# First batch's features_a ahead of its features_b, another order in the load queue, and a store a tile at the end

## The chip, the cores and the metric

The kernel runs on one core of a Trainium2 chip. The time is device microseconds of one execution; three runs of the kernel before took 345.2, 345.32 and 345.74 us, median 345.32. The profile is of one further execution.

## The reference

x is (16, 512, 256) and adj (16, 512, 512), both float32. For each of the 16 batches:

```python
Xw = X @ Wv + bv
sj = Xw @ aw[:d, 0]
si = Xw @ aw[d:, 0]
e = leaky_relu(sj[:, None, :] + si[:, :, None] + ab[0], 0.2)
alpha = A * exp(e)
transition = alpha / (sum(alpha, -1, keepdims=True) + 1e-12)
H, Xk = 0, X
for k in range(3):
    H = H + Xk @ Wk[k] + bk[k]
    Xk = einsum('bij,bjd->bid', transition, Xk)
out = layernorm(X + relu(H))
```

The kernel folds aw into Wv (two dot products a row, columns SJ and SI of the weights) and uses that the hops may be applied to X @ Wk instead of X: hop 1 is transition @ (X W2), to which X W1 is added, hop 2 is transition on that, to which X W0 is added.

## The kernel before

**Work of one batch.** A batch has four row tiles of 128. Each product is done three times (high times high, high times low, low times high), since every operand is split into an fp32r high part and the rest. `features_b` multiplies x by W0 and the two folded columns (258 columns, 6 products a tile), `features_a` by W2 and W1 (512 columns, 6 products a tile). Both write the four banks `feat_ps`, one a tile. `keep_xw0` (VectorE, L706) takes features_b out; `high_g2` (ScalarE, L550 and L551) and `low_g2` (VectorE, L720) take features_a out. `spread_si` (four transposes, L419) turns the si column into rows for the first three batches; later ones go through DRAM (`si_nodes`, L318 and L325).

**Alpha.** For each of four sources j: `leaky` (L565) and `exponential` (L571) on ScalarE, `turn_adj` (a transpose of adj, L695) and `make_alpha` (L728) on VectorE or GpSimd, `high_alpha` (L733 on VectorE, L575 on ScalarE), `low_alpha` on GpSimd (L929). `hop1` (L434 to L436) of source j waits for its low_alpha, `hop2` (L450 to L454) for hop 1 taken out by `leave_hop1` (L740 to L745).

**Order.** Each engine runs one list of instructions, written out by hand, with semaphores between the engines; nothing is scheduled at run time. All loads stand in one queue of SyncE, in the order they are written. The main loop does, for a batch b: hop 1 of b, `features_a` of b + 1, hop 2 of b with `features_b` of b + 2 (b + 3 later) between its tiles.

**The start.** SyncE loads x of batch 0 by four DMAs of 32 partitions (`load_res`, L297), Wv, W0, W2 and W1, adj of batch 0, x of batch 1, and then the blocks for later batches. aw comes as one row on ScalarE's queue and is spread over the partitions by a product (`spread_aw`, L461) and a copy. TensorE runs warm-up products (L476), `spread_aw`, more warm-ups, transposes x of batch 0 (`turn_natural`, L409), sums the biases (`sum_bias`, L466 and L468), runs three more warm-ups, and then

```python
for t in range(NT):
    features_b(FIRST, t)
spread_si(FIRST)
for t in range(NT):
    features_a(FIRST, t)          # turn_natural(SECOND) behind t == 1
begin_hop1()                      # features_b(SECOND, j), then hop 1 of source j into three banks
```

**The end.** The last batch's four tiles are measured on VectorE; mean and deviation come from GpSimd, a power of two columns at a time (L947). ScalarE scales tiles 0 and 1, VectorE tiles 2 and 3 (L845). The stores are eight DMAs of 32 partitions and two tiles each, four on SyncE's and four on ScalarE's queue (L275). The kernel ends when SyncE has seen all of them land.

Of the kernel before, what the change touches and what calls it, by code (L numbers as in the profile page):

```python
# [5 lines left out]
ALU = mybir.AluOpType  # L6
ACT = mybir.ActivationFunctionType
F32 = mybir.dt.float32
# [6 lines left out]
WARM_UPS = (6, 4, 3)  # L15
# [39 lines left out]
def gnn_resnorm(nc, x, adj, Wv, bv, aw, ab, Wk, bk, out):  # L55
# [21 lines left out]
    with ExitStack() as ctx:  # L77
# [26 lines left out]
        aw_sb = sb("aw_sb", [1, 2 * D])  # L104
# [58 lines left out]
        aw_spread = sem("aw_spread")  # L163
        aw_kept = sem("aw_kept")
# [10 lines left out]
        wa_split = sem("wa_split")  # L175
        natural_turned = sem("natural_turned")
        x_loaded = [sem(f"x_loaded{s}") for s in range(2)]
        res_loaded = [sem(f"res_loaded{s}") for s in range(2)]
# [55 lines left out]
        aw_ps = si_ps[:, :]  # L234
# [51 lines left out]
        def _(sp):  # L286
# [79 lines left out]
            sp.wait_ge(stored[1], 16 * NQ * (B // 2 + 1))  # L366
# [3 lines left out]
        def _(pe):  # L370
            def split_product(ps, c0, c1, n, t):

                for dt in range(DT):
                    if t == 0:
                        pe.wait_ge(xt_split, DT * n.at + dt + 1)
                        if n == FIRST and c0 == WA:
                            pe.wait_ge(w0_split, dt + 1)
                    xh = xt_high[:, slot3(n), dt, t * P:(t + 1) * P]
                    xl = xt_low[:, slot3(n), dt, t * P:(t + 1) * P]
                    pe.matmul(ps, xh, w_high[:, dt, c0:c1], start=(dt == 0), stop=False)  # L380
                    pe.matmul(ps, xh, w_low[:, dt, c0:c1], start=False, stop=False)  # L381
                    mm = pe.matmul(ps, xl, w_high[:, dt, c0:c1], start=False, stop=(dt == DT - 1))  # L382
                return mm

            def features_b(n, t):
                if n == SECOND or n == THIRD:
                    pe.wait_ge(g2_out, tile_of(batch(n.at - 1), t))
                if n == FOURTH:
                    pe.wait_ge(xw0_kept, tile_of(THIRD, t))
                if n.at > FOURTH.at:  # L390
                    pe.wait_ge(g2_out, tile_of(batch(n.at - 2), t))
                split_product(feat_ps[:, t, 0:WB], WA, WA + WB, n, t).then_inc(featB_done, 1)

            def features_a(n, t):
                if n.at < THIRD.at:
                    pe.wait_ge(xw0_kept, tile_of(n, t))
                elif n != LAST:
                    pe.wait_ge(xw0_kept, tile_of(batch(n.at + 1), t))
                else:
                    pe.wait_ge(g2_out, tile_of(batch(n.at - 1), t))  # L400
                split_product(feat_ps[:, t, 0:WA], 0, WA, n, t).then_inc(featA_done, 1)

            def turn_natural(n):

                pe.wait_ge(res_loaded[n.slot], 16 * NQ)
                after(pe, xt_split, DT * n.at)
                for dt in range(DT):
                    for t in range(NT):
                        mm = pe.transpose(natural_bank(dt)[:, t * P:(t + 1) * P], x_res[:, n.slot, t, dt::DT],  # L409
                                          ident[:, :])  # L410
                    mm.then_inc(natural_turned, 1)
# [46 lines left out]
            def spread_aw():  # L458
                pe.wait_ge(bias_ones_made, 1)
                pe.wait_ge(aw_loaded, 16)  # L460
                pe.matmul(aw_ps, ones[0:1, :], aw_sb[:, :], start=True, stop=True).then_inc(aw_spread, 1)  # L461

            def sum_bias():
# [48 lines left out]
            spread_aw()  # L512
            warm_up(WARM_UPS[1])
# [3 lines left out]
            warm_up(WARM_UPS[2])  # L517
# [16 lines left out]
        def _(act):  # L534
# [100 lines left out]
            act.dma_start(aw_sb[:, :], aw.rearrange("e o -> o e")).then_inc(aw_loaded, 16)  # L635
            act.dma_start(bv_sb[:, :], bv.rearrange("(o e) -> o e", o=1)).then_inc(bv_loaded, 16)
            act.dma_start(ab_col[:, :], ab.partition_broadcast(P)).then_inc(ab_loaded, 16)
            act.preload_act_table(ACT.Exp)
            act.wait_ge(aw_spread, 1)
            act.copy(aw_row[:, :, :].rearrange("p m e -> p (m e)"), aw_ps).then_inc(aw_kept, 1)  # L640
            high_x(FIRST, 0)
            high_x(FIRST, 1)
            act.wait_ge(w0_loaded, 16)
            for dt in range(DT):
                act.copy(w_high[:, dt, WA:WA + D], w_raw[:, dt, WA:WA + D]).then_inc(w0_high_made, 1)
            act.wait_ge(dots_made, 2 * DT)
            act.copy(w_high[:, :, WA + D:], w_raw[:, :, WA + D:]).then_inc(folded_high_made, 1)
            act.wait_ge(bias_summed, 1)
            act.copy(bv_row[:, :], bv_ps).then_inc(bv_kept, 1)
            act.copy(bias_row[:, 0:D], bias_ps).then_inc(bias_sum_kept, 1)  # L650
            act.wait_ge(wa_loaded, 2 * 16)
            act.copy(w_high[:, :, 0:WA], w_raw[:, :, 0:WA]).then_inc(wa_high_made, 1)
            leaky(FIRST, 0)
            exponential(FIRST, 0)
            leaky(FIRST, 1)
            exponential(FIRST, 1)
            high_g2(FIRST, 0)
            high_x(SECOND, 0)
            high_x(SECOND, 1)
            high_g2(FIRST, 1)  # L660
            leaky(FIRST, 2)
            exponential(FIRST, 2)
            high_g2(FIRST, 2)
            leaky(FIRST, 3)
            exponential(FIRST, 3)
            high_g2(FIRST, 3)
# [7 lines left out]
            store_last(act, 1, slice(0, EARLY))  # L674
            act.wait_ge(last_normalised, NT - EARLY)
            store_last(act, 1, slice(EARLY, NT))
# [3 lines left out]
        def _(dve):  # L680
# [81 lines left out]
            def add_residual(b, t):  # L762

                if t == 0:
                    after(dve, stored[b.slot], 16 * NQ * b.pair)
                    dve.wait_ge(res_loaded[b.slot], 16 * NQ * (b.pair + 1))
# [57 lines left out]
            def finish_last():  # L824
# [15 lines left out]
                dve.wait_ge(stats_made, NT)  # L840
                gather_moments(LAST, range(EARLY, NT))

                dve.wait_ge(inv_std_made, LAST.at + 2)
                for t in range(EARLY, NT):
                    dve.tensor_scalar(y[:, LAST.slot, t, :], y[:, LAST.slot, t, :],  # L845
# [5 lines left out]

            dve.wait_ge(wv_loaded, 16)
            dve.wait_ge(aw_kept, 1)
            for half, column in enumerate((WA + SJ, WA + SI)):
                for dt in range(DT):
# [4 lines left out]
            low_x(FIRST, 0)  # L860
            low_x(FIRST, 1)
            dve.wait_ge(folded_high_made, 1)
            dve.tensor_tensor(w_low[:, :, WA + D:], w_raw[:, :, WA + D:], w_high[:, :, WA + D:].bitcast(F32),
                              ALU.subtract).then_inc(folded_split, 1)

# [11 lines left out]
            dve.wait_ge(bias_sum_kept, 1)  # L877
            for t in range(NT):
                keep_xw0(FIRST, t)
# [7 lines left out]
            low_x(SECOND, 0)  # L887
            low_x(SECOND, 1)
            low_g2(FIRST, 0)
            low_g2(FIRST, 1)  # L890
# [4 lines left out]
            low_g2(FIRST, 2)  # L895
            low_g2(FIRST, 3)
# [10 lines left out]
        def _(pool):  # L907
# [55 lines left out]
            def iteration(b, n=None, x=None, last=None):  # L963
# [25 lines left out]
            pool.dma_start(bk_rows[:, :], bk).then_inc(bk_loaded, 16)  # L989
# [10 lines left out]

            for dt in range(DT):
# [3 lines left out]
            pool.wait_ge(wa_high_made, 1)  # L1005
            pool.tensor_tensor(w_low[:, :, 0:WA], w_raw[:, :, 0:WA], w_high[:, :, 0:WA].bitcast(F32),
                               ALU.subtract).then_inc(wa_split, 1)
# [29 lines left out]
```

## Time and profile before

| | |
|---|---|
| median of three runs | 345.32 us |
| the profiled execution | 346.31 us, span 344.5 us |
| TensorE busy | 335.0 us (97% of the span) |
| VectorE, ScalarE, GpSimd busy | 274.4, 256.9, 245.2 us |
| DMA | 45.83 MB, mean 133 GB/s |
| granted TensorE clock, mean | 0.994 |

Busy shares are of one execution. The span runs from the first instruction to the last; the profiled execution took 1.8 us more. The profile's clock line shows nine tenths or more in all slices but the last, also in the first microseconds, where the spacing of the products is twice that of later ones; there the spacing is what to read.

### The profile page before, as it was taken

The page shows a single profiled execution, that of the slowest core. Times are in us where ns is not written, and L with a number is a line of the kernel's source. Part 1 is how long each engine was busy: PE and PEld are TensorE (multiplying, and loading weights), DVE is VectorE, ACT ScalarE, POOL GpSimd, SP SyncE. Part 2 cuts the span into 40 slices and gives each one's busy share as a digit, 9 for nine tenths or more (in the row PEclk, how much of TensorE's full clock was granted, in tenths as well). Part 3 has the DMA queues.
Part 4 walks back from the last instruction along what each step waited for, and adds up shares of the span by engine and source line. Part 5 has one row for each costly group of instructions (what it writes and reads, how often), then busy time and mean ns, then how long its engine had stood idle before and what let it go on. Part 6 is the DMA issues. An engine that isn't in the chain of part 4 may idle for free.

```text
span 344.5 us, 6868 instructions
## 1 busy us (share of the span) xinstructions
PE 335.0 (97%) x2351; PEld 311.3 (90%) x2351; DVE 274.4 (80%) x689; ACT 256.9 (75%) x603; POOL 245.2 (71%) x280
## 2 busy tenths in 40 slices
PE   8999999999999999999999999999999999999992
PEld 4879899898999999898999989899998989999992
DVE  1588899597987979798897979889797967877675
ACT  2485948769697896969689696968969695979741
POOL 2426786967779596877959687786959775686822
PEclk9999999999999999999999999999999999999997
DMA  7999935897658488776848767684737573222204
GB/s 199 196 184 186 151 66 136 127 197 124 155 133 145 127 139 192 122 169 136 146 126 146 171 122 185 132 163 118 138 95 124 141 127 100 88 61 67 61 3 122
DMA packets 85162, 45.83 MB, mean 133 GB/s; under 512 B 33411, under 2 KB 83335, under 8 KB 85128
## 3 DMA queue, kind: packets, MB, share of 16 engines
q1 hardware_dynamic: 84628, 45.13, 64.5%
q8 instruction: 18, 0.29, 0.4%
q10 hardware_dynamic: 468, 0.27, 0.2%
q14 instruction: 16, 0.13, 0.2%
q0 software_dynamic: 32, 0.00, 0.0%
HBM read 36.97 MB, written 8.42 MB: 132 GB/s over the span
## 4 chain that ended last, share of the span: by engine, by line
PE 94%; DVE 4%; issue 1%; POOLq 0%; POOL 0%; DVEq 0%
PE feat_ps L380 13%; PE feat_ps L381 13%; PE feat_ps L382 13%; PE hop_ps L434 8%; PE hop_ps L436 8%; PE hop_ps L435 8%; PE hop_ps L451 8%; PE hop_ps L454 8%; PE hop_ps L450 8%; PE feat_ps L476 2%; PE hop_ps L409 1%; DVE h L758 1%; PE si_ps L461 1%; DVE at L695 1%; DVE y L768 1%
## 5 line engine op out<-in xcount | busy, mean ns | idle before, releaser
L929 POOL TENSOR_TENSOR alpha_low<-expo,alpha_high 128x512 fp32r<-128x512 f32 x64 | 85.4, 1358 | 8.6 <-DVE alpha_high L733 8.6
L380 PE MATMUL feat_ps<-w_high,xt_high 128*128 128x512 f32 (+1 forms) x256 | 87.5, 342 | 0.3 <-DVE xw L706 0.2
L381 PE MATMUL feat_ps<-w_low,xt_high 128*128 128x512 f32 (+1 forms) x256 | 87.3, 341 | 0.0
L382 PE MATMUL feat_ps<-w_high,xt_low 128*128 128x512 f32 (+1 forms) x256 | 87.3, 341 | 0.0
L434 PE MATMUL hop_ps<-g_high,alpha_high 128*128 128x258 f32 x256 | 72.7, 284 | 0.4 <-DVE g L745 0.4
L436 PE MATMUL hop_ps<-g_high,alpha_low 128*128 128x258 f32 x256 | 72.4, 283 | 0.0
L435 PE MATMUL hop_ps<-g_low,alpha_high 128*128 128x256 f32 x256 | 72.0, 281 | 0.0
L916 POOL TENSOR_TENSOR g_low<-g,g_high 128x256 fp32r<-128x256 f32 x60 | 51.6, 860 | 28.1 <-ACT g_high L581 28.0
L451 PE MATMUL hop_ps<-g_high,alpha_low 128*128 128x256 f32 x240 | 67.1, 279 | 0.0
L454 PE MATMUL hop_ps<-g_low,alpha_high 128*128 128x256 f32 x240 | 67.1, 279 | 0.0
L450 PE MATMUL hop_ps<-g_high,alpha_high 128*128 128x256 f32 x240 | 67.0, 279 | 0.0
L768 DVE SCALAR_TENSOR_TENSOR y<-h,x_res 128x256 f32<-128x256 f32 x64 | 59.9, 935 | 3.8
L586 ACT ACTIVATE squares<-y,total 128x256 f32<-128x256 f32 x60 | 30.6, 510 | 41.0 <-DVE y L768 39.8
L380 PEld LDWEIGHTS feat_ps<-w_high,xt_high 128*128 128x128 f32 x256 | 48.7, 190 | 6.0 <-issue 0.5
L382 PEld LDWEIGHTS feat_ps<-w_high,xt_low 128*128 128x128 f32 x256 | 48.9, 191 | 5.8
L381 PEld LDWEIGHTS feat_ps<-w_low,xt_high 128*128 128x128 f32 x256 | 48.8, 191 | 5.3
L720 DVE TENSOR_TENSOR g_low<-feat_ps,g_high 128x256 fp32r<-128x256 f32 x64 | 26.5, 417 | 31.9 <-ACT xw L551 30.2
L434 PEld LDWEIGHTS hop_ps<-g_high,alpha_high 128*128 128x128 f32 x256 | 48.4, 189 | 0.6 <-DVE g L745 0.6
L435 PEld LDWEIGHTS hop_ps<-g_low,alpha_high 128*128 128x128 f32 x256 | 48.6, 190 | 0.0
L436 PEld LDWEIGHTS hop_ps<-g_high,alpha_low 128*128 128x128 f32 x256 | 48.4, 189 | 0.0
L451 PEld LDWEIGHTS hop_ps<-g_high,alpha_low 128*128 128x128 f32 x240 | 45.1, 188 | 0.8
L450 PEld LDWEIGHTS hop_ps<-g_high,alpha_high 128*128 128x128 f32 x240 | 45.0, 188 | 0.7
(88 smaller groups left out, 682.6 us busy)
## 6 DMA issues: line engine op xcount, KB each, us to landing
a_blk<-in_adj_dram SPq DMA_DIRECT2D x64, 256.0 KB, 5.3
x_res<-in_x_dram SPq DMA_DIRECT2D x64, 128.0 KB, 2.7
out_dram<-y SPq DMA_DIRECT2D x60, 128.0 KB, 2.9
x_blk<-in_x_dram SPq DMA_DIRECT2D x56, 128.0 KB, 4.3
si_row<-si_nodes SPq DMA_DIRECT2D x13, 256.0 KB, 3.6
w_raw<-in_L_gnn_Wk_dram SPq DMA_DIRECT2D x3, 256.0 KB, 4.2
wv_sb<-in_L_gnn_Wv_dram SPq DMA_DIRECT2D x1, 256.0 KB, 3.7
out_dram<-y SPq DMA_DIRECT2D x4, 64.0 KB, 1.8
```

Source lines behind the costliest of these rows:

```text
L380: pe.matmul(ps, xh, w_high[:, dt, c0:c1], start=(dt == 0), stop=False)
L381: pe.matmul(ps, xh, w_low[:, dt, c0:c1], start=False, stop=False)
L382: mm = pe.matmul(ps, xl, w_high[:, dt, c0:c1], start=False, stop=(dt == DT - 1))
L434: pe.matmul(ps[:, 0:D + 2], ah, g2_high[:, j, :], start=(j == 0), stop=False)
L435: pe.matmul(ps[:, 0:D], ah, g2_low[:, j, :], start=False, stop=False)
L436: mm = pe.matmul(ps[:, 0:D + 2], al, g2_high[:, j, :], start=False, stop=(j == NT - 1))
L450: pe.matmul(ps, ah, g1_high[:, j, :], start=(j == 0), stop=False)
L451: pe.matmul(ps, al, g1_high[:, j, :], start=False, stop=False)
L454: mm = pe.matmul(ps, ah, g1_low[:, j, :], start=False, stop=(j == NT - 1))
L768: dve.scalar_tensor_tensor(out=y[:, b.slot, t, :], in0=h[:, t % 2, :], scalar=0.0, in1=x_res[:, b.slot, t, :], op0=ALU.max, op1=ALU.add, a ...
L916: pool.tensor_tensor(g1_low[:, t, :], g1[:, t, :], g1_high[:, t, :].bitcast(F32), ALU.subtract).then_inc(g1_split, 1)
L929: pool.tensor_tensor(alpha_low[:, n.slot, j, :], expo[:, j, :], alpha_high[:, n.slot, j, :].bitcast(F32), ALU.subtract).then_inc(alpha_spl ...
```

## The change

- TensorE does `features_a(FIRST)` first, then `turn_natural(SECOND)`, `features_b(FIRST)`, `spread_si(FIRST)`, all four tiles of `features_b(SECOND)`, and then hop 1 of batch 0 from all sources. The waits on `feat_ps` follow the new order: `features_b(FIRST)` waits for `low_g2` of the tile, `features_b(SECOND)` for `keep_xw0` of batch 0.
- The queue of SyncE: x of batch 0 by tiles (four DMAs over 128 partitions with a semaphore each), W2 and W1, aw spread over 128 partitions by the DMA itself, Wv, W0, x of batch 1, and only then adj of batch 0.
- `spread_aw` and its copy are gone; the warm-ups are eight and three instead of six, four and three. bk is loaded on ScalarE's queue instead of GpSimd's.
- The transposes of x run tile by tile, as the tiles land. The split of W2 and W1 is cut in two halves, one on GpSimd, one on VectorE.
- On ScalarE and VectorE, `high_g2`, `low_g2` and the split of x of batch 1 stand ahead of the alphas of batch 0 instead of between them.
- At the end each tile is stored by one DMA over 128 partitions: tiles 0 and 3 by SyncE, 1 and 2 by ScalarE; tiles 2 and 3 are measured and scaled singly.

```diff
-WARM_UPS = (6, 4, 3)
+WARM_UPS = (8, 3)
...
-        def store_last(engine, queue, tiles):
-
-            for q in range(queue * NQ // 2, (queue + 1) * NQ // 2):
-                engine.dma_start(out_d[LAST.at, q][:, tiles],
-                                 y[q * Q:(q + 1) * Q, LAST.slot, tiles]).then_inc(stored[LAST.slot], 16)
+        def store_last(engine, t):
+
+            engine.dma_start(out[LAST.at].rearrange("(q t c) d -> t q c d", t=NT, c=Q)[t],
+                             y[:, LAST.slot, t]).then_inc(stored[LAST.slot], 16)
...
+            def load_first():
+                for t in range(NT):
+                    sp.dma_start(x_res[:, FIRST.slot, t], x[FIRST.at].rearrange("(q t c) d -> t q c d", t=NT, c=Q)[t]).then_inc(first_x_loaded[t], 16)
...
-            load_res(FIRST)
+            load_first()
+            for c, k in enumerate((2, 1)):
+                sp.dma_start(w_raw[:, :, c * D:(c + 1) * D], wk_d[k]).then_inc(wa_loaded, 16)
+            sp.dma_start(aw_row[:, :, :].rearrange("p m e -> p (m e)"),
+                         aw.rearrange("e o -> (o e)").partition_broadcast(P)).then_inc(aw_loaded, 16)
             sp.dma_start(wv_sb[:, :, :], wv_d).then_inc(wv_loaded, 16)
             sp.dma_start(w_raw[:, :, WA:WA + D], wk_d[0]).then_inc(w0_loaded, 16)
-            for c, k in enumerate((2, 1)):
-                sp.dma_start(w_raw[:, :, c * D:(c + 1) * D], wk_d[k]).then_inc(wa_loaded, 16)
+            load_res(SECOND)
             load_a(FIRST)
-            load_res(SECOND)
...
-            store_last(sp, 0, slice(0, EARLY))
-            sp.wait_ge(last_normalised, NT - EARLY)
-            store_last(sp, 0, slice(EARLY, NT))
+            store_last(sp, 0)
+            sp.wait_ge(last_normalised, 2)
+            store_last(sp, 3)
...
                 for j in range(NT):
-                    features_b(SECOND, j)
                     for t in range(HOP_BANKS):
                         hop1(FIRST, t, (j,))
...
             warm_up(WARM_UPS[0])
-            spread_aw()
-            warm_up(WARM_UPS[1])
             pe.wait_ge(ident_made, 1)
             turn_natural(FIRST)
             sum_bias()
-            warm_up(WARM_UPS[2])
+            warm_up(WARM_UPS[1])
+            for t in range(NT):
+                features_a(FIRST, t)
+            turn_natural(SECOND)
             pe.wait_ge(folded_split, 1)
             for t in range(NT):
                 features_b(FIRST, t)
             spread_si(FIRST)
-            pe.wait_ge(wa_split, 1)
             for t in range(NT):
-                features_a(FIRST, t)
-                if t == 1:
-                    turn_natural(SECOND)
+                features_b(SECOND, t)
...
+            high_g2(FIRST, 1)
+            high_g2(FIRST, 2)
+            high_g2(FIRST, 3)
             high_x(SECOND, 0)
             high_x(SECOND, 1)
...
+            for j in range(NT):
+                leaky(FIRST, j)
+                exponential(FIRST, j)
...
+                dve.wait_ge(stats_made, 3)
+                gather_moments(LAST, (2,))
                 leave_hop2(LAST, 3)
                 add_residual(LAST, 3)
                 measure(LAST, 3)
...
                 for t in range(EARLY, NT):
+                    dve.wait_ge(inv_std_made, LAST.at + t)
...
-                    inverse_std(b, 1, slice(EARLY, NT))
+                    inverse_std(b, 1, slice(2, 3))
+                    inverse_std(b, 2, slice(3, 4))
```

## Rows read from the trace of the kernel before

**Rows 1.** The page, chain that ended last: share of the span by engine.
```profile
PE 94%; DVE 4%; issue 1%; POOLq 0%; POOL 0%; DVEq 0%
```
**Rows 2.** Timeline of TensorE, 0 to 40 us: start, duration, engine, line, operation, count.
```profile
8.06 1.91 PE L409 MATMUL hop_ps<-ident,x_res 128*128 128x128 f32 x8
...
13.34 0.42 PE L380 MATMUL feat_ps<-w_high,xt_high 128*128 128x258 f32 x1
...
15.71 0.31 PE L382 MATMUL feat_ps<-w_high,xt_low 128*128 128x258 f32 x1
```
**Rows 3.** Timeline of TensorE, 20 to 41 us.
```profile
21.26 1.11 PE L409 MATMUL hop_ps<-ident,x_res 128*128 128x128 f32 x8
...
25.26 0.36 PE L380 MATMUL feat_ps<-w_high,xt_high 128*128 128x258 f32 x1
...
32.51 0.60 PE L419 MATMUL si_ps<-ident,xw 128*128 128x128 f32 x4
33.49 0.39 PE L434 MATMUL hop_ps<-g_high,alpha_high 128*128 128x258 f32 x1 [0.38 <-DVE g L745]
...
35.03 0.39 PE L380 MATMUL feat_ps<-w_high,xt_high 128*128 128x512 f32 x1
...
40.66 0.28 PE L450 MATMUL hop_ps<-g_high,alpha_high 128*128 128x256 f32 x1
```
**Rows 4.** Timeline of all engines, 11.5 to 40 us: the alphas of batch 0.
```profile
18.65 0.69 ACT L565 ACTIVATE expo<-si_ps,xw 128x512 f32<-128x512 f32 x1 [5.05 <-PE si_ps L419]
...
20.10 0.69 DVE L728 TENSOR_TENSOR expo<-at,expo 128x512 f32<-128x512 f32 x1 [0.99 <-ACT expo L571]
...
20.83 0.43 DVE L733 CAST alpha_high<-expo 128x512 fp32r<-128x512 f32 x1
...
21.18 0.70 DVE L695 STREAM_TRANSPOSE at<-a_blk 128x512 f32<-128x512 f32 x1
...
21.34 1.28 POOL L929 TENSOR_TENSOR alpha_low<-expo,alpha_high 128x512 fp32r<-128x512 f32 x1 [5.29 <-DVE alpha_high L733]
...
21.80 1.37 DVE L728 TENSOR_TENSOR expo<-at,expo 128x512 f32<-128x512 f32 x1
...
23.71 1.30 POOL L929 TENSOR_TENSOR alpha_low<-expo,alpha_high 128x512 fp32r<-128x512 f32 x1 [1.09 <-DVE alpha_high L733]
```
**Rows 5.** DMA view, packet count: 334 to 340 us, then 292.5 to 299 us.
```profile
DMA packets 576, 0.52 MB, mean 87 GB/s; under 512 B 64, under 2 KB 576, under 8 KB 576
...
DMA packets 597, 0.53 MB, mean 82 GB/s; under 512 B 84, under 2 KB 596, under 8 KB 596
```
**Rows 6.** Windows: stretch, length, busy by engine, clock, DMA share, GB/s.
```profile
1.75:2.75 1.00, 1.00 (x3) 0.74 (x3) 0.00 (x0) 0.72 (x1) 0.76 (x4) 1.00 0.76 233
...
341.00:341.50 0.50, 0.00 (x0) 0.00 (x0) 0.49 (x2) 0.00 (x0) 0.00 (x0) 0.50 0.34 76
341.50:342.00 0.50, 0.00 (x0) 0.00 (x0) 0.00 (x0) 0.00 (x0) 0.00 (x0) 0.50 1.04 277
...
343.50:344.00 0.50, 0.00 (x0) 0.00 (x0) 0.00 (x0) 0.00 (x0) 0.00 (x0) 0.50 0.00 0
```
**Rows 7.** Line L297 from 0 to 3 us: issues and landing of batch 0's x.
```profile
L297 SPq DMA_DIRECT2D x_res<-in_x_dram x4: 396/419/468, 0.7 to 2.2; - x4
...
DMA to landing us min/median/max: 2.4/2.9/3.6
```
**Rows 8.** Line L293 from 5 to 9 us: batch 0's adj.
```profile
L293 SPq DMA_DIRECT2D a_blk<-in_adj_dram x4: 487/544/1286, 5.1 to 6.8; - x4
...
DMA to landing us min/median/max: 6.0/7.1/8.7
```
**Rows 9.** Timeline of all engines, 331 to 346 us: the end.
```profile
340.02 0.70 POOL L947 TENSOR_TENSOR inv_std<-variance,minus_half 128x2 f32<-128x2 f32 x1
340.46 1.86 SPq L275 DMA_DIRECT2D out_dram<-y  x4
...
340.75 0.74 DVE L845 TENSOR_SCALAR y<-y,moments,inv_std 128x256 f32<-128x256 f32 x2 [1.08 <-POOL inv_std L947]
```

More of the change, by code:

```diff
@@ L175, in gnn_resnorm @@
         wa_split = sem("wa_split")
+        wa1_split = sem("wa1_split")
         natural_turned = sem("natural_turned")
         x_loaded = [sem(f"x_loaded{s}") for s in range(2)]
+        first_x_loaded = [sem(f"first_x_loaded{t}") for t in range(NT)]
         res_loaded = [sem(f"res_loaded{s}") for s in range(2)]
@@ L375, in split_product @@
                         pe.wait_ge(xt_split, DT * n.at + dt + 1)
-                        if n == FIRST and c0 == WA:
-                            pe.wait_ge(w0_split, dt + 1)
+                        if n == FIRST:
+                            if c0 == WA:
+                                pe.wait_ge(w0_split, dt + 1)
+                            else:
+                                pe.wait_ge((wa_split, wa1_split)[dt], 1)
                     xh = xt_high[:, slot3(n), dt, t * P:(t + 1) * P]
@@ L385, in features_b @@
             def features_b(n, t):
-                if n == SECOND or n == THIRD:
-                    pe.wait_ge(g2_out, tile_of(batch(n.at - 1), t))
+                if n == FIRST:
+                    pe.wait_ge(g2_out, tile_of(FIRST, t))
+                if n == SECOND:
+                    pe.wait_ge(xw0_kept, tile_of(FIRST, t))
+                if n == THIRD:
+                    pe.wait_ge(g2_out, tile_of(SECOND, t))
                 if n == FOURTH:
@@ L394, in features_a @@
             def features_a(n, t):
-                if n.at < THIRD.at:
-                    pe.wait_ge(xw0_kept, tile_of(n, t))
+                if n == SECOND:
+                    pe.wait_ge(xw0_kept, tile_of(SECOND, t))
+                elif n == FIRST:
+                    pass
                 elif n != LAST:
@@ L403, in turn_natural @@
             def turn_natural(n):
[L405 to L408, printed above, removed]
+                if n == SECOND:
+                    pe.wait_ge(res_loaded[n.slot], 16 * NQ)
+                    pe.wait_ge(xt_split, DT * n.at)
+                for t in range(NT):
+                    if n == FIRST:
+                        pe.wait_ge(first_x_loaded[t], 16)
+                    for dt in range(DT):
                         mm = pe.transpose(natural_bank(dt)[:, t * P:(t + 1) * P], x_res[:, n.slot, t, dt::DT],
                                           ident[:, :])
-                    mm.then_inc(natural_turned, 1)
+                        if t == NT - 1:
+                            mm.then_inc(natural_turned, 1)
             def spread_si(n):
@@ L456, in hop2, with sum_bias @@
                     mm.then_inc(hop2_done, 1)
-            def spread_aw():
+            def sum_bias():
                 pe.wait_ge(bias_ones_made, 1)
-                pe.wait_ge(aw_loaded, 16)
-                pe.matmul(aw_ps, ones[0:1, :], aw_sb[:, :], start=True, stop=True).then_inc(aw_spread, 1)
-            def sum_bias():
                 pe.wait_ge(bk_loaded, 16)
@@ L516, in _ @@
             sum_bias()
-            warm_up(WARM_UPS[2])
+            warm_up(WARM_UPS[1])
+            for t in range(NT):
+                features_a(FIRST, t)
+            turn_natural(SECOND)
             pe.wait_ge(folded_split, 1)
@@ L645, in _ @@
                 act.copy(w_high[:, dt, WA:WA + D], w_raw[:, dt, WA:WA + D]).then_inc(w0_high_made, 1)
+            high_g2(FIRST, 0)
             act.wait_ge(dots_made, 2 * DT)
             act.copy(w_high[:, :, WA + D:], w_raw[:, :, WA + D:]).then_inc(folded_high_made, 1)
[L648 to L657, printed above, removed]
+            high_g2(FIRST, 1)
+            high_g2(FIRST, 2)
+            high_g2(FIRST, 3)
             high_x(SECOND, 0)
             high_x(SECOND, 1)
[L660 to L666, printed above, removed]
+            for j in range(NT):
+                leaky(FIRST, j)
+                exponential(FIRST, j)
             high_alpha(FIRST, 3)
@@ L850, in _ @@
             dve.memset(bias_row[:, SI:WB], 0.0)
+            low_x(FIRST, 0)
+            low_x(FIRST, 1)
+            dve.wait_ge(wa_high_made, 2)
+            dve.tensor_tensor(w_low[:, 1, 0:WA], w_raw[:, 1, 0:WA], w_high[:, 1, 0:WA].bitcast(F32),
+                              ALU.subtract).then_inc(wa1_split, 1)
             dve.wait_ge(wv_loaded, 16)
-            dve.wait_ge(aw_kept, 1)
+            dve.wait_ge(aw_loaded, 16)
             for half, column in enumerate((WA + SJ, WA + SI)):
@@ L859, in _ @@
                     dve.wait_ge(dots_made, half * DT + dt + 1)
-            low_x(FIRST, 0)
-            low_x(FIRST, 1)
+            low_g2(FIRST, 0)
             dve.wait_ge(folded_high_made, 1)
@@ L864, in _ @@
                               ALU.subtract).then_inc(folded_split, 1)
+            low_g2(FIRST, 1)
             dve.wait_ge(bv_kept, 1)
@@ L877, in _ @@
             dve.wait_ge(bias_sum_kept, 1)
+            low_g2(FIRST, 2)
+            low_g2(FIRST, 3)
+            low_x(SECOND, 0)
+            low_x(SECOND, 1)
             for t in range(NT):
@@ L886, in _ @@
             high_alpha(FIRST, 1)
[L887 to L890, printed above, removed]
             turn_adj(FIRST, 3)
@@ L999, in _ @@
             pool.memset(var_eps[:, :], VAR_EPS)
+            pool.wait_ge(wa_high_made, 1)
+            pool.tensor_tensor(w_low[:, 0, 0:WA], w_raw[:, 0, 0:WA], w_high[:, 0, 0:WA].bitcast(F32),
+                               ALU.subtract).then_inc(wa_split, 1)
             for dt in range(DT):
```

35 lines of the change are left out of this document (14 added, 21 removed).

## The prediction

> **What bounds the kernel now.** I read the page's chain of waits first: 94% of the chain that ended last is TensorE [rows 1]. So the middle of the kernel, where TensorE never stops, is not moved by this change; only the two ends can be: the time until TensorE's first real product and the waits up to the end of the first `begin_hop1`, and the time after its last product. I then read TensorE's timeline of the start. The eight transposes of batch 0's x end at 9.97 us, and the first product of `features_b(FIRST)` starts at 13.34; between them lie `sum_bias` and three warm-up products. The next eleven products take 2.37 us, 0.215 apart [rows 2]. That is the spacing of 258 columns at 1.2 GHz; afterwards they run at the 2.4 GHz level, 60 products in 7.25 us or 0.121 each [rows 3]. TensorE reaches `features_a(SECOND)` at 35.03 [rows 3], so 21.69 us lie between first product and that point, nearly without a wait.
>
> **The first batch's alpha chain.** This is what the reordering touches. Call L the start of the first `leaky` (18.65 now). The timeline of ScalarE, VectorE and GpSimd shows the first `alpha_low` finished at 22.62, L + 3.97, and the second at 25.01, L + 6.36 [rows 4]. Today TensorE fills this time with `features_a(FIRST)`, the transposes of SECOND and one tile of `features_b(SECOND)`; `begin_hop1` starts at 25.26 [rows 3], after both. That cover is what the change takes away: behind `spread_si(FIRST)` only `features_b(SECOND)` is left, 24 x 0.121 = 2.9 us.
>
> I work the new chain out from the same rows. VectorE is free of source 1 at about L + 4.95 (0.1 before the second `alpha_low` starts). Source 2 needs a transpose (0.70), a product (0.64 to 0.69 alone, 1.37 beside GpSimd) and a copy (0.43); with 1.3 on GpSimd it is ready between L + 8.2 and L + 8.9, and I take 8.5. Source 3 needs one more product, a copy on ScalarE (about 0.6) and 1.3 on GpSimd: L + 10.15. TensorE wants 9 x 0.121 = 1.09 us per source, so it waits before each of the four and ends source 3 at L + 11.25. `spread_si(SECOND)` follows, and the last tile of hop 1 waits for `leave_hop1`, before which VectorE now has two transposes of x, four `keep_xw0` and one transpose of adj (some 3.4 us behind the product of source 3), then 0.85: L + 12.35. Its products take 1.54, 33.49 to 35.03 [rows 3]. The end is L + 13.9; without any wait it would be L + 9.8. So 4.1 us are exposed, and the reordering pays only if the start comes forward by more.
>
> **When the new start comes.** The x of batch 0 is now four DMAs, one a tile, whose DRAM side has an outermost dimension of 4 (q), then 32 rows; before it was 32 rows outermost. The trace tells what that means. In a stretch with only four stores of 32 partitions, 576 packets were moved, 64 of them under 512 B: 4 x 128 rows of data and 16 completion packets for each DMA. In a stretch with four x_res loads and one write of `si_nodes`, there are 597 packets, 84 of them under 512 B [rows 5]. Four loads have 64 small ones; the si write has 16 runs of 128 B of data, and so 4 completion packets. Its DRAM side is [4, 4, 32]: it is the one DMA in the loop with 4 outermost, and it finished in 4 parts where all others finish in 16. I read this as four DMA engines in place of sixteen, for each x tile and for each of the last stores. The trace does not show which four, or what four carry when they are full. The bounds: if every tile took other engines, the load would cost what it does now; if all take the same four, it queues there, and I take this.
>
> The Trainium skill says the same of the rule and adds which: in "DMA: Bandwidth & Descriptors", section "Why a DMA increments its semaphore by 16 and not by 1", a transfer is cut over the largest count up to 16 that divides the outermost sizes of both sides, and the hardware queues use the lowest-numbered engines. The 4 completion packets agree with the first half; that all tiles share four engines no run here shows. Its Specifications give about 27 GiB/s an engine, from which I estimate 4.5 us for 512 KB on four; by that figure the sum below would come to about 350 us.
>
> Price from rows: while x is loaded now, 233 GB/s go through at a busy share of 0.76 [rows 6], 19.2 GB/s per busy engine; the full stretch of the last stores gives 16.6 (277 at 1.04). I take 19.2, the nearest to an uncrowded x load: 77 GB/s on four, 6.8 us for 524 KB. First bytes at 1.75, last at 8.6. The first x DMA, issued at 0.7, lands 2.4 later [rows 7], about 0.8 after its bytes: so the last tile lands at 9.4 (5.8 now: 2.2 + 3.6). Two transposes then take 0.6 (eight take 1.91 [rows 2]): 10.0. From there TensorE has the same `sum_bias` and three warm-ups as now, 13.34 - 9.97 = 3.4: first product at 13.4. The other path is shorter: two copies of x and one of half of w_high on ScalarE, about 0.6 each, and half of the split on GpSimd, about 1.2, end near 13.0. The weights for features_a follow x on the same engines (32 KB each, 1.7 us, landing about 11.1), just in time. So the start is not brought forward at all. `spread_aw` and its copy go, and two more warm-ups come; both lie before the x tiles land and are worth nothing.
>
> **Sum of the head.** From 13.4: `features_a(FIRST)` 5.63 (24 products in 40.66 - 35.03 [rows 3]), the slow level again for about as long as now, 1.1; transposes of SECOND 1.0; `features_b(FIRST)` 2.9; from its last product to the first leaky 1.37 as now. L = 25.4, end 39.3 against 35.03: **4.3 us lost**. If the clock rose at once it would be 3.2, if 2.5 us later 5.5. adj of batch 0 landed at 15.5 (6.8 + 8.7 [rows 8]); behind x, the weights, the 256 KB aw broadcast and the second x, on the loaded engines, I expect 20 to 21. VectorE asks for it at about 24.6, so its 4 us of cover hide the move; past that each us costs one. x of THIRD, adj of SECOND and what SP issues behind them come later by the same 5 us, and so do their readers. bk goes from GpSimd's queue to ScalarE's; at 10.0 it is long there. The dots, w0 and low_g2 lie beside features_a.
>
> **Sum of the tail.** Now the last two tiles are scaled by 341.49 [rows 9], each queue issues a second store at 341.9, the last bytes move shortly before 343.5 and the span ends at 344.5. GpSimd's power takes 0.70 for two columns and now comes twice for one column, at about 0.55 each (my estimate), begun earlier: that puts the last tile's y at nearly the same 341.45, and one issue less behind it saves 0.4. But the four stores, 512 KB, go to four engines: from 341.3, where bytes start now [rows 6], at 77 GB/s until 348.1, **4.6 us more**. By the slowest store rate it is 5.7, and with the tiles on different engines 0.4 less than now.
>
> Together 8.9 us. The profiled execution took 346.3 us with a span of 344.5; it becomes 355.2, and the median of the runs, 345.3, becomes 354.2. I forecast **354.0 us**.
>
> **Rivals.** (1) The tiles spread over all engines: one transfer over 128 partitions moves as four over 32 do. The si write's 4 packets speak against it, its tiny size for caution. Then x lands at 5.8, the first product comes at 9.8, the end of `begin_hop1` at 35.7, +0.7; the tail gains 0.4: 345.6, no change. The same page's "Rules for kernel authors" advises one 128-partition transfer over disjoint partition parts, which is on this rival's side. (2) Faster: as (1), and sources 2 and 3 follow at GpSimd's pace of 1.3 us, because no product of VectorE is slowed beside it. Hop 1 then ends 1.2 earlier, 34.5; with the tail 344.4. It decides if the last x tile lands before about 5.1 us, or if source 3 is ready by L + 9. The 1.37 product of rows 4 speaks against it. (3) Four engines, but the chain stays covered, since sources come as fast as TensorE takes them: head +0.2, tail +4.6: 350.1. Against it stand L + 3.97 and L + 6.36, which no reordering shortens.
>
> **Numbers.** Forecast 0.73, its own range 350.5 to 358; (3) 0.08; (1) 0.12; (2) 0.07. Below 348 lie (1) and (2), above 357 the slowest engine rate with a late clock: 348 to 357. A change under 0.2% (0.7 us) can't be told from none. Slower is the forecast, (3) and a little of (1): 0.83; same 0.10; faster 0.07.
>
> **What would show it.** The x_res tiles landing one after another, the last near 9 us; few completion packets in the start and in the end (4 a tile, 16 for the four last stores); a DMA share near 0.25 after 341 with bytes moving for 6 to 8 us; TensorE waiting for alpha_low before each source of the first hop, near 4 us in all. If the last tile lands before 6 us, or the last stores show 64 completion packets, the prediction is wrong in its main term.

## The result, and the profile after

The changed kernel takes 359.25 us (median of four runs, 358.85 to 362.52), the kernel before 345.53 beside it (345.20 to 346.63): a ratio of 1.041, 95% interval 1.035 to 1.048. The forecast was 354.0, and the range ended at 357. So it is slower, as forecast, but by 13.7 us and not by 8.7. The profiled execution took 359.59 us with a span of 357.8.

First TensorE's timeline of the start after the change, with two rows of ScalarE in it, the first copy of w_high and the first `leaky` (columns as in [rows 2]).

```profile
5.13 0.67 PE L424 MATMUL hop_ps<-ident,x_res 128*128 128x128 f32 x2
7.80 0.70 PE L424 MATMUL hop_ps<-ident,x_res 128*128 128x128 f32 x2 [2.00 <-DMA x_res<-in_x_dram]
9.96 0.70 PE L424 MATMUL hop_ps<-ident,x_res 128*128 128x128 f32 x2 [1.45 <-DMA x_res<-in_x_dram]
12.23 0.70 PE L424 MATMUL hop_ps<-ident,x_res 128*128 128x128 f32 x2 [1.57 <-DMA x_res<-in_x_dram]
...
14.84 1.14 ACT L652 CAST w_high<-w_raw 128x512 fp32r<-128x512 f32 x2 [1.01 <-DMA w_raw<-in_L_gnn_Wk_dram]
...
16.96 0.76 PE L386 MATMUL feat_ps<-w_high,xt_high 128*128 128x512 f32 x1 [0.45 <-POOL w_low L1009]
...
29.48 0.69 ACT L574 ACTIVATE expo<-si_ps,xw 128x512 f32<-128x512 f32 x1 [3.10 <-PE si_ps L435]
...
42.99 0.39 PE L386 MATMUL feat_ps<-w_high,xt_high 128*128 128x512 f32 x1
```

The four pairs of transposes show when each x tile landed, the last at 12.2; before, all eight stood together at 8.06 [rows 2]. The first product is at 16.96 (13.34 before), the first leaky at 29.48 (18.65 [rows 4]), and `features_a(SECOND)`, the point up to which I summed, at 42.99 (35.03 [rows 3]). The head lost 7.96 us. The waits of TensorE over the whole kernel name the two that came in, neither of which the kernel before has:

```profile
PE hop_ps L424 <- DMA x_res<-in_x_dram: 5.0, 3, 2.0
PE hop_ps L450 <- POOL alpha_low L936: 3.6, 3, 1.4
```

The end: the DMA view from 343 to 358 us, GB/s in each of 40 slices and the packets, which answers to [rows 5].

```profile
GB/s 0 27 202 186 183 249 347 194 11 0 0 0 0 0 0 0 8 33 60 57 85 90 96 96 96 96 60 16 14 25 63 76 74 96 98 98 57 5 0 0
DMA packets 1104, 1.05 MB, mean 70 GB/s; under 512 B 80, under 2 KB 1104, under 8 KB 1104
```

Two windows of 1 us out of it, columns as in [rows 6], share and GB/s last:

```profile
351.00:352.00 1.00, 0.00 (x0) 0.00 (x0) 0.00 (x0) 0.00 (x0) 0.00 (x0) 0.50 0.27 93
...
353.00:354.00 1.00, 0.00 (x0) 0.00 (x0) 0.00 (x0) 0.00 (x0) 0.00 (x0) 0.50 0.21 17
```

The first bump is the stores of batch 14, wide as ever: 4 x 16 = 64 small packets. The second is the last batch: 16 small packets for four stores, 4 each, a share of a quarter, and a plateau of 96 to 98 GB/s with a hole in it. TensorE's last product, after the change and then before:

```profile
345.01 0.28 PE L470 MATMUL feat_ps<-g_low,alpha_high 128*128 128x256 f32 x1
```

```profile
337.55 0.28 PE L454 MATMUL feat_ps<-g_low,alpha_high 128*128 128x256 f32 x1
```

It ends at 345.29, and the span at 357.8: 12.5 us, where the kernel before needs 6.7 (337.83 to 344.5). So 7.46 of the loss is there when TensorE ends (half a microsecond of the head's 7.96 has come back by then), 5.85 come behind it, together 13.3: the loss of the profiled executions, 359.59 - 346.31.

### The profile page after: what moved, and what is told of

Same layout as the page of the kernel before. It is cut to its first block, busy times and chain, and to the rows that moved or that the text cites. A ratio compares the mean times of both kernels' runs of the same rounds, so it can differ in the third digit from the quotient of the medians.

```text
span 357.8 us, 6861 instructions
## 1 busy us (share of the span) xinstructions
PE 334.1 (93%) x2347; PEld 310.1 (87%) x2347; DVE 275.4 (77%) x690; ACT 256.8 (72%) x603; POOL 244.1 (68%) x281
## 4 chain that ended last, share of the span: by engine, by line
PE 86%; DVE 4%; DMA 3%; POOL 1%; SPq 1%; issue 1%; ACT 1%; POOLq 0%; DVEq 0%
PE feat_ps L386 12%; PE feat_ps L387 12%; PE feat_ps L388 12%; PE hop_ps L450 8%; PE hop_ps L452 8%; PE hop_ps L451 8%; PE hop_ps L467 8%; PE hop_ps L470 8%; PE hop_ps L466 8%; DMA w_raw<-in_L_gnn_Wk_dram 3%; DVE expo L731 1%; SPq L294 1%; DVE at L698 1%; POOL alpha_low L936 0%; PE si_ps L435 0%
## 5 line engine op out<-in xcount | busy, mean ns | idle before, releaser
L771 DVE SCALAR_TENSOR_TENSOR y<-h,x_res 128x256 f32<-128x256 f32 x64 | 58.5, 915 | 3.7
L723 DVE TENSOR_TENSOR g_low<-feat_ps,g_high 128x256 fp32r<-128x256 f32 x64 | 26.7, 418 | 35.5 <-ACT xw L560 33.8
## 6 DMA issues: line engine op xcount, KB each, us to landing
aw_row<-in_L_gnn_aw_dram SPq DMA_DIRECT2D x1, 256.0 KB, 11.1
wv_sb<-in_L_gnn_Wv_dram SPq DMA_DIRECT2D x1, 256.0 KB, 12.2
```

Source lines behind the costliest of these rows:

```text
L771: dve.scalar_tensor_tensor(out=y[:, b.slot, t, :], in0=h[:, t % 2, :], scalar=0.0, in1=x_res[:, b.slot, t, :], op0=ALU.max, op1=ALU.add, a ...
```

## The experiments

### Which part costs it: the shape of the transfers

The first run keeps the changed kernel and its one transfer a tile, but puts 128 rows outermost in DRAM. It moves as many bytes in runs of 1 KB, yet the rows of the first and of the last batch then stand in another order.

```diff
-x[FIRST.at].rearrange("(q t c) d -> t q c d", t=NT, c=Q)[t]
+x[FIRST.at].rearrange("(p t) d -> t p d", t=NT)[t]
-out[LAST.at].rearrange("(q t c) d -> t q c d", t=NT, c=Q)[t]
+out[LAST.at].rearrange("(p t) d -> t p d", t=NT)[t]
```

> The changed kernel, but the four x tiles of batch 0 and the four last stores take the rows of a batch as (p t) instead of (q t c): the same 128 KB over 128 partitions in rows of 1 KB, with 128 outermost on the DRAM side instead of 4 (the rows of batch 0 and of the last batch so stand in another order; the work is the same). Theory (an outermost 4 puts each tile on four engines): 64 completion packets for the four last stores, last x tile near 6 us, first product near 10 us, the time falls by some 13 us to 345.5 +- 1. Rival (one tile over 128 partitions is slow as such, whatever is outermost): about 359, as the changed kernel. Rival (the new order of the features is what costs): the tail's 5.8 us at most come back, 353.

Measured: 347.58 us (ten runs; ratio to before 1.0056, 1.0019 to 1.0093). The same view of its last 9 us:

```profile
GB/s 137 205 182 210 187 155 223 387 323 200 123 0 0 0 0 0 0 0 0 0 0 0 0 59 341 341 346 328 341 351 223 0 0 0 0 0 0 0 0 0
DMA packets 1152, 1.05 MB, mean 117 GB/s; under 512 B 128, under 2 KB 1152, under 8 KB 1152
```

The four stores now leave 64 small packets (128 less the 64 of batch 14) and run at about 341 GB/s for under 2 us instead of 96 for nearly 8. Queue, partitions, bytes and the 1 KB runs are as they were; the outermost dimension is another, and with it which rows stand together in DRAM. So the first rival of this run falls: a transfer over 128 partitions is not slow as such, one with 4 outermost is. The second, that the new order of the features costs, falls with it, as its 353 is missed by far. The time itself is 2 us above the expected 345.5, and the ten runs lie far apart: from 345.05 at a mean granted clock of 0.994 to 349.56 at 0.975.

Three runs cut it up, with the 32-partition transfers of the kernel before put back for the load, for the stores, and for both. The edits in short:

```diff
-for t in range(NT):
-    sp.dma_start(x_res[:, FIRST.slot, t], x[FIRST.at].rearrange(...)[t])
+for q in range(NQ):                      # load
+    sp.dma_start(x_res[q * Q:(q + 1) * Q, FIRST.slot], res_d[FIRST.at, q])
-store_last(sp, 0) ... store_last(sp, 3)
+store_last(sp, 0, slice(0, EARLY)) ... store_last(sp, 0, slice(EARLY, NT))   # stores
```

> The changed kernel with one thing undone: x of batch 0 comes by four DMAs of 32 partitions again (32 outermost). Theory: the last of x lands near 6 us, the first product starts near 10 instead of 17, features_a(SECOND) near 35.5 instead of 43.0; total 359.3 - 7.5 = 351.8, the tail as in the changed kernel. Rival (the new order of the features and of the queue costs the head, not the four engines): first product early, but features_a(SECOND) still beyond 40 and the time above 356.

> The changed kernel with one thing undone: the last batch is stored by eight DMAs of 32 partitions and two tiles again; tiles 2 and 3 are still measured and scaled singly. Theory: from the last product to the end 6.8 us instead of 12.5; total 359.3 - 5.7 = 353.6, and the head as in the changed kernel. Rival (the tail lost its time in the single measuring and scaling, not in the stores): no gain, 359.

> Both of the last two edits together: the reordering, the queue's order and aw by the queue without any transfer on four engines. Theory: the first product comes 3.5 us earlier than before the change, TensorE waits about 3.6 us for alpha_low of batch 0 before the sources of hop 1, the two cancel: 345.9, within 0.3% of before. Rival (the alpha chain is covered when the start is early): about 342.5. Rival (the longer queue ahead of adj of batch 0 makes adj late): above 348, with VectorE waiting for a_blk.

Measured, beside 345.99 for the kernel before: wide load 354.48, wide stores 354.10 (one run each), both 347.36 (ten runs; ratio 1.0047, 1.0021 to 1.0073). The load alone gives back 4.8, the stores 5.2, both 11.9. The stores did what was expected, to 0.5 us. The load missed its 351.8 by 2.7, and both together came 0.47% above before and not within 0.3%. TensorE's timeline with the wide load, at its first products, behind its third wait for `alpha_low`, and at `features_a(SECOND)`:

```profile
9.86 0.77 PE L386 MATMUL feat_ps<-w_high,xt_high 128*128 128x512 f32 x1 [0.77 <-POOL w_low L1009]
10.42 0.63 PE L387 MATMUL feat_ps<-w_low,xt_high 128*128 128x512 f32 x1
10.85 0.63 PE L388 MATMUL feat_ps<-w_high,xt_low 128*128 128x512 f32 x1
...
32.27 0.58 PE L450 MATMUL hop_ps<-g_high,alpha_high 128*128 128x258 f32 x1 [1.40 <-POOL alpha_low L936]
32.65 0.41 PE L451 MATMUL hop_ps<-g_low,alpha_high 128*128 128x256 f32 x1
32.86 0.42 PE L452 MATMUL hop_ps<-g_high,alpha_low 128*128 128x258 f32 x1
...
37.86 0.39 PE L386 MATMUL feat_ps<-w_high,xt_high 128*128 128x512 f32 x1
```

and with both wide:

```profile
9.92 0.47 PE L387 MATMUL feat_ps<-w_high,xt_high 128*128 128x512 f32 x1 [1.06 <-POOL w_low L1010]
10.23 0.40 PE L388 MATMUL feat_ps<-w_low,xt_high 128*128 128x512 f32 x1
10.47 0.40 PE L389 MATMUL feat_ps<-w_high,xt_low 128*128 128x512 f32 x1
...
35.14 0.39 PE L387 MATMUL feat_ps<-w_high,xt_high 128*128 128x512 f32 x1
```

Both start at 9.9, 3.4 us before the kernel before does, and the one with both wide still reaches `features_a(SECOND)` only at 35.14 (35.03 before [rows 3]): the reordering uses the whole lead up. That profile is of the fastest of its ten runs, 345.88. The starts of the first 512-column products also stand 0.43 apart in the one, the spacing of 1.2 GHz, and about 0.235 in the other, that of 2.4 GHz: when the clock rises differs between executions with the same start. With the wide load it is also back at 1.2 GHz behind the third wait (starts 0.215 apart, where 0.12 is usual). These two stretches at the low clock are why `features_a(SECOND)` comes there at 37.86 and not at the expected 35.5. They are the likely reason, too, why the two parts give back less one by one than together.

The other way round, each narrow transfer alone in the kernel before:

> The kernel before with the changed end alone: tiles 2 and 3 measured and scaled singly, one store a tile over 128 partitions; the start is untouched. Theory (four engines carry every such store): the tail after the last product is 12.5 us as in the changed kernel instead of 6.7, so the time is 345.5 + 5.9 = 351.4 us. Rival (the two ends hurt only together, because the late start shifts transfers into the tail): under 348.

> The kernel before with one edit: x of batch 0 loaded a tile at a time with the 4-outermost source, all behind the same semaphore. Theory: the last tile lands at about 12.2 instead of 5.8 and TensorE's transposes begin there instead of at 8.06, so the first product comes some 4 us later and the time is 349.5 us. Rival (the load only hurts in the new order, where the weights are needed at once): 345.5.

Measured, beside 344.99, with two runs each: the end alone 351.37 (ratio 1.0195, 1.0141 to 1.0248), the load alone 352.74 (1.0234, 1.0180 to 1.0289). The first is on the number, 6.4 us above the runs beside it. The second costs 7.8 us, not 4: there TensorE has all eight transposes behind one wait, and x lands still later than in the changed kernel. Its line in TensorE's timeline:

```profile
14.05 1.96 PE L410 MATMUL hop_ps<-ident,x_res 128*128 128x128 f32 x8 [5.80 <-DMA x_res<-in_x_dram]
```

The two alone cost 14.1 us in sum, the whole change 13.7.

### Why x took until 12.2 and not 9.4

That was open in my sum. Three causes were named: the loads queued behind x disturb it (A), the four engines stall without them (B), or the 4-byte copies of `ab` hold them up (C). One run lets SyncE wait for the last x tile before it issues the weights (A or B), the other moves the issue of `ab`, which goes to 128 partitions as 128 copies of 4 bytes (C).

```diff
 load_first()
+sp.wait_ge(first_x_loaded[NT - 1], 16)
```
```diff
-act.dma_start(ab_col[:, :], ab.partition_broadcast(P)).then_inc(ab_loaded, 16)
 act.preload_act_table(ACT.Exp)
 high_x(FIRST, 0)
 high_x(FIRST, 1)
+act.dma_start(ab_col[:, :], ab.partition_broadcast(P)).then_inc(ab_loaded, 16)
```

> The changed kernel, but SyncE waits for the fourth x tile of batch 0 before it issues W2 and W1 and what follows. What is open: the last tile landed at 12.2 instead of the predicted 9.4, and four data packets, one on each of the four engines, took 2.3 to 2.4 us from 5.2 on. Theory A (the loads queued behind x disturb it): no packet above 1 us, the last tile at about 9.8. Theory B (the four engines, or what stands on other queues, stall without them): the same long packets and the last tile at 12.2. In either case the weights land some 4 to 5 us behind x, so that the first product comes no earlier than 16 (A) or near 19 (B), and the time is 358 to 363.

> The changed kernel with one issue moved: ab, a single number spread over 128 partitions by 128 copies of 4 bytes on ScalarE's queue, is issued behind the two copies of x instead of at 1.6 us. Theory C (these copies, on the move from 3.5 to 7.5, hold up the four engines of the x load): the packets of 2.3 to 2.4 us are gone, the last tile lands at about 9.8 instead of 12.2, the first product comes 2 us earlier and the time is 357. Rival: packets and landing as before, 359.2.

Measured: 361.22 (one run) and 361.21 (two runs; ratio 1.0438). First x by itself: the windows (DMA share and GB/s last), then the last transposes in TensorE's timeline.

```profile
3.60:5.10 1.50, 1.48 (x4) 0.66 (x2) 0.00 (x0) 0.00 (x0) 0.00 (x0) 1.00 0.28 95
5.70:6.90 1.20, 0.00 (x0) 0.00 (x0) 0.00 (x0) 0.00 (x0) 0.00 (x0) 1.00 0.04 9
7.50:9.60 2.10, 0.81 (x4) 0.62 (x4) 0.00 (x0) 0.00 (x0) 0.00 (x0) 0.70 0.27 97
```

```profile
10.74 0.70 PE L425 MATMUL hop_ps<-ident,x_res 128*128 128x128 f32 x2 [0.74 <-DMA x_res<-in_x_dram]
```

The same two views of the late `ab`:

```profile
3.60:4.80 1.20, 1.20 (x4) 0.67 (x2) 0.00 (x0) 0.00 (x0) 0.00 (x0) 1.00 0.27 96
...
7.00:9.00 2.00, 0.64 (x2) 0.25 (x2) 0.00 (x0) 0.00 (x0) 0.00 (x0) 1.00 1.09 220
```

```profile
9.29 0.70 PE L424 MATMUL hop_ps<-ident,x_res 128*128 128x128 f32 x2 [1.64 <-DMA x_res<-in_x_dram]
11.67 0.70 PE L424 MATMUL hop_ps<-ident,x_res 128*128 128x128 f32 x2 [1.68 <-DMA x_res<-in_x_dram]
```

By themselves the four engines move 95 to 97 GB/s, 24 each, more than I took. Three things came on top. The bytes begin slowly: in the first run 8, 27 and 70 GB/s in the three half microseconds from 2.0 on; this start was not studied further. While the 4-byte copies pass there is a hole of over a microsecond (9 GB/s; 19 in the changed kernel from 5.7 to 6.9); with the copies moved, it is gone, which speaks for C, in one profile. Packets of over 1 us are in neither run while x is loaded. And as soon as the weights run on all sixteen engines, each engine moves about 220/16 = 13.8 GB/s, and four of them 55. By this estimate a tile of 131 KB takes 2.4 us, and 2.38 lie between 9.29 and 11.67. By itself it takes 1.45 (9.29 to 10.74 in the other run). So A holds too, for 1.5 us of the 2.8, though its own 9.8 is missed, since the slow beginning and the hole are still there. Neither run is faster. In the first the weights come later instead: the first product, at 16.76, has waited 1.74 for their split. And C's 357 is missed, as the last tile gains only 0.56 us. That run then took 6.88 us from the third source of hop 1 to `features_a(SECOND)`, where the changed kernel took 4.39 (38.60 to 42.99). Its timeline there:

```profile
38.26 0.58 PE L450 MATMUL hop_ps<-g_high,alpha_high 128*128 128x258 f32 x1 [1.41 <-POOL alpha_low L936]
38.64 0.42 PE L451 MATMUL hop_ps<-g_low,alpha_high 128*128 128x256 f32 x1
38.85 0.42 PE L452 MATMUL hop_ps<-g_high,alpha_low 128*128 128x258 f32 x1
...
45.14 0.39 PE L386 MATMUL feat_ps<-w_high,xt_high 128*128 128x512 f32 x1
```

Behind the third wait for `alpha_low` its products stand 0.215 apart instead of 0.12: the clock fell to 1.2 GHz in the waits (granted clock 0.50 from 38 to 42 us), which it did not do in the profile of the changed kernel (1.00 there).

### Can the early start be kept?

More warm-ups in the all-wide kernel, and three versions that give the alphas their cover back. The second edit is TensorE's new order in short; the lists of ScalarE and VectorE follow it.

```diff
-WARM_UPS = (8, 3)
+WARM_UPS = (10, 6)
```

> The changed kernel with the load and the stores of 32 partitions (all wide), and ten and six warm-up products instead of eight and three, which fill the two gaps on TensorE before the first product (4.9 to 5.7 and 8.9 to 9.9). Theory: what is left of the loss in the all-wide kernel (347.4 us against 345.5) is partly the clock: in two of its sisters' profiles the 512-column products run 0.43 apart until 14 to 15 us, in the all-wide profile 0.235 from the first one, and that one execution took 345.9. If the gaps before decide when the clock rises, all runs come near 346.0. Rival: the gaps don't decide it, 347.4 as without the extra products.

```diff
-features_a(FIRST, 0..3); turn_natural(SECOND); features_b(FIRST, 0..3); spread_si(FIRST)
-features_b(SECOND, 0..3); begin_hop1()
+features_a(FIRST, 0..1); features_b(FIRST, 2, 3, 0, 1); spread_si(FIRST)
+features_a(FIRST, 2); turn_natural(SECOND); features_a(FIRST, 3)
+begin_hop1()                             # features_b(SECOND, j) ahead of each source
```

> All wide, and the cover of batch 0's alphas given back: TensorE does features_a of tiles 0 and 1, features_b of tiles 2, 3, 0, 1, spread_si, features_a of tiles 2 and 3 with the transposes of SECOND between them, and features_b(SECOND, j) again between the sources of hop 1; aw is spread by a product after the bias sums in place of the last warm-ups. Theory (the reordering loses what the early start wins because TensorE waits for alpha_low): first product near 9.9, waits for alpha_low under 1 us in place of 3.6, features_a(SECOND) at 31.5 to 33.7 instead of 35.0, time 342 to 344.5 us, below the kernel before. Rival (the chain of alphas, not the cover, sets the end: first leaky + 14): with the first leaky at 18 to 19, features_a(SECOND) at 32 to 33 but with 3 us of waits. Second rival (the early start is worth nothing, as the clock stays low longer when more columns stand at the start): no faster than 345.5.

> The covered version with VectorE's list mended: the second bias dots stand ahead of low_g2 of tile 1, and the transposes of adj for sources 2 and 3 ahead of the split of x of SECOND; aw is spread by its product while x of batch 0 is still on its way, and six warm-up products stand before the first real one. Theory (in the covered version VectorE's chain set the end: first leaky at 19.2, last alpha_low at 31.0, though TensorE waited for alpha_low only 0.8 us): the last alpha_low comes 1.6 us earlier after the first leaky and the first leaky 0.5 us earlier, features_a(SECOND) at 33.0 to 33.5 instead of 34.8, the time 344.2 us; if the clock is also up at the first product, 343. Rival (the time doesn't follow the head: other stages give it back): features_a(SECOND) earlier, but 345.5 to 346.

> As the mended covered version, but aw by the load queue (behind Wv) as in the change instead of by a product, with ten and six warm-up products. Theory: with ten and six warm-ups the all-wide kernel had the clock up at its first product, so the first two tiles of features_a end at 12.6; the folded columns wait for the 128 copies of aw until about 13 plus 1.9 of dots and 0.6, so features_b starts near 15.3 and the first leaky comes at 18.8, features_a(SECOND) at 33.0 to 33.5, time 343.5 to 344.5. Rival (the aw copies in the queue hold up Wv and W0 so much that the early start is idle time): first leaky after 20, features_a(SECOND) past 35, 346.

Measured: more warm-ups 345.27 (ratio to its own runs of before 1.0029, 0.9999 to 1.0059; without them 1.0047, and the intervals overlap, so what they gain is not settled). Its ten runs fall into two groups that go with the clock: six at a mean granted clock of 0.994 or 0.995 took 345.10 to 345.32, four at 0.984 to 0.989 took 346.56 to 347.46. The profile is of the second group, with products 0.215 apart behind the second and third wait for `alpha_low` and `features_a(SECOND)` at 36.62. The others: covered 345.95 (1.0030, 1.0008 to 1.0053); covered and mended 346.74 (1.0047, 1.0017 to 1.0078); with aw by the queue 346.90 (1.0042, 1.0014 to 1.0069). None beats the kernel before, and my three forecasts of 342 to 344.5 are wrong. TensorE's timeline in the covered kernel:

```profile
10.22 0.77 PE L389 MATMUL feat_ps<-w_high,xt_high 128*128 128x512 f32 x1 [1.09 <-POOL w_low L1028]
...
28.48 0.38 PE L455 MATMUL hop_ps<-g_high,alpha_high 128*128 128x258 f32 x1 [0.32 <-POOL alpha_low L955]
31.05 0.39 PE L455 MATMUL hop_ps<-g_high,alpha_high 128*128 128x258 f32 x1 [0.52 <-POOL alpha_low L955]
...
34.80 0.39 PE L389 MATMUL feat_ps<-w_high,xt_high 128*128 128x512 f32 x1
```

The waits for `alpha_low` fall from 3.6 to 0.8 us and the start is at 10.2, yet `features_a(SECOND)` begins at 34.80. Its first leaky came at 19.23, no earlier than the 18.65 of before: two tiles of `features_a`, half of them at the low clock, stand ahead of `features_b` until 14.5, and `keep_xw0` then waits on VectorE until 17.05 behind `low_g2` and the bias dots. From the first leaky on it takes 15.6, and the profile's chain of waits shows VectorE nearly all the way from 23.6 to 33.2: transposes, products and copies, not TensorE, set the end. The mended one shows 34.91, with its first leaky at 19.75; its first product comes at 12.39 already, so it has little of the early start. In the version with aw by the queue the first leaky is early at last, 17.84, and adj is not there (timelines of VectorE and TensorE):

```profile
19.65 0.71 DVE L716 STREAM_TRANSPOSE at<-a_blk 128x512 f32<-128x512 f32 x1 [2.55 <-DMA a_blk<-in_adj_dram]
...
23.92 0.36 PE L391 MATMUL feat_ps<-w_high,xt_high 128*128 128x258 f32 x1 [2.37 <-DVE xt_low L722]
```

VectorE waits 2.55 us for adj, and TensorE 2.37 for the split of x queued behind it on VectorE. `features_a(SECOND)` begins at 35.08.

## Why the prediction went wrong, step by step

- **Four engines for the load and for the last stores: right.** 4 completion packets a transfer, a share of 0.27, and 96 GB/s that become 341 when the outermost dimension is 128. The Trainium skill says which four ("DMA: Bandwidth & Descriptors", "Why a DMA increments its semaphore by 16 and not by 1"): the lowest-numbered. That all four tiles shared one set of four agrees with the plateau of 96 GB/s over all of them; which four of the sixteen they were, no run here shows.
- **The price of the load: the step that failed.** I took 19.2 GB/s an engine for x throughout and the last tile at 9.4; it landed near 12.2. The engines gave 24 while alone and about 13.8 once the weights ran beside them on all sixteen, the bytes began slowly, and there was a hole of over a microsecond that went when the copies of `ab` were moved. The row I priced from [rows 6] has all sixteen engines on x with no weights beside it, so it could show none of this. The path that I called the shorter one was late too, and in the end the longer: the weights landed at 14.8, not 11.1, so their split was done not near 13.0 but just before 16.96, 0.45 after TensorE's last warm-up. So the first product came at 16.96 instead of 13.4: 3.6 of the 3.7 us by which the head was short (8.0 lost, 4.3 forecast). The Trainium skill's figure of about 27 GiB/s an engine (the same page, Specifications) had given an estimate of 4.5 us for the 512 KB; the trace does not agree: at the measured 96 GB/s it would be 5.5, and it took about ten.
- **The low clock at the start**: 3.5 us of 512-column products at 0.43, about 1.6 lost against my 1.1. From first product to first leaky 12.5 against 12.0.
- **The uncovered alpha chain: right in its mechanism and nearly in its size.** First leaky to `features_a(SECOND)` took 13.51, forecast 13.9; three waits for `alpha_low`, 3.6 us (I had four, 4.1 with the rest). Two misses set each other off: source 2 was ready about 0.6 later than I took, and the last tile of hop 1 did not wait for `leave_hop1`. And there was luck: adj landed at 27.0 (issued at 15.7, 11.3 us on its way), not at 20 to 21, later than the 24.6 at which I had VectorE ask for it; it cost nothing because VectorE came to it only at 28.65. The all-wide kernel shows the chain without the narrow transfers: a lead of 3.4 us gone by 35.14.
- **The tail: right in its mechanism, 1.25 short.** 5.85 against 4.6. The bytes began 4.0 us behind the last product, where I had 3.5, and moved from 349.25 to 357.0, 7.75 us and not 6.8. The plateau of 96 GB/s is above the 77 that I took, but it is reached only after two microseconds, and a hole of about a microsecond stands in its middle (17 GB/s from 353 to 354). The run with the end alone has the same hole (20 GB/s from 345 to 346). No copies of `ab` pass there; what makes it was not found. The two powers of one column took 0.55 and 0.63, near the 0.55 I put, and cost next to nothing: the last tile was scaled 3.75 us behind the last product, before the change 3.66.
- **The rivals.** (1) falls, as the narrow transfers over 128 partitions did not move as four over 32 do; its no change is what the kernel is worth once its transfers are wide, at 0.5% above before. (2), faster, found no support: no version with the early start came below the kernel before. (3) falls with the three waits for `alpha_low`; a covered chain, in another order, was built and took 15.6 us from first leaky to the end of the head.

## What to carry to other kernels

Read the outermost dimension of both sides of a transfer before its partition count: here 4 outermost was four engines, though the tile went over 128 partitions. Price such a transfer from a stretch with the neighbours it will have: the four engines fell from 96 to about 55 GB/s when wide transfers ran beside them. And an earlier start is worth only what the chain behind it lets through: here from the first leaky on nothing came in under 13.5 us, whatever filled the time before.

## What was not expected of the hardware

Four engines moved 95 to 97 GB/s, somewhat over a quarter of the 341 of sixteen storing alone, and about 55 GB/s beside wide traffic. While one load of 128 copies of 4 bytes passed, there was a hole of over a microsecond in another queue's traffic (9 GB/s in 5.7 to 6.9), which was gone when it was issued later; the hole in the last stores has no such load beside it. And in three waits of 0.9 to 1.4 us, one soon after the other, TensorE's clock fell in some executions (products 0.215 apart in the late-`ab` run) and not in others of the same order of work (0.12 in the changed kernel).
